# Layer 0 end: unsplit F32 products for projection and key fold, another layout of the folded queries

## The chip, the cores and the metric

One Trainium2 chip, 8 cores, each with its own copy of the program and its own share of the tokens at the end. The time is that of the slowest core in device microseconds; it is the median of the executions shown. TensorE is called PE, VectorE DVE, ScalarE ACT, GpSimd POOL and SyncE SP, as in the profile.

## The reference, cut to what matters

Two layers over 2048 tokens of width 256. In both, attention and a feed-forward part read the same normed input and are added to the residual.

```python
x = L0_attn_hidden_states
xn = _layernorm(x)
x = x + _L0_attn_ref(xn, ...) + _L0_ffn_ref(xn, ...)
xn = _layernorm(x)
x = x + _L1_attn_ref(xn, ...) + _L1_ffn_ref(xn, ...)
```

Layer 0 attention is linear: 16 heads of 16, `qp = elu(q) + 1`, `kp = elu(k) + 1`, `attn = qp @ (kp^T v) / (qp . sum(kp) + EPS)`, then `attn @ o_w.T + o_b`. Its feed-forward part is `silu(x @ w_gate) * (x @ w_up)` with 1024 inner columns; of each 4 neighbours the two with the largest magnitude are kept, and the result goes through `w_down`. Layer 1 has causal softmax attention with 16 heads of 128 and biases, and a mixture of 16 experts with 4 chosen per token, plus a shared expert.

## The kernel before

Every core computes layer 0 for all 2048 tokens, since all of them are keys in layer 1, and layer 1 for its own 256 tokens (`OWN`). Keys are never made: the own queries are multiplied with the key weights (the key fold, `qk = q Wk^T`), and the scores are `qk` times the normed tokens.

Precision: a product of F32 numbers is made of three fp32r products. Each operand is split into a high part (a copy that rounds to fp32r, by ACT) and a low part (the difference, by DVE or POOL), and `PARTS` lists high x high, high x low, low x high. `w0h`/`w0l` (called `wh`, `wl`) hold the parts of the weights, `xTh`/`xTl` those of the turned normed tokens, `qkh`/`qkl` those of the folded queries, `hsh`/`hsl` those of the kept inner activations. A few small products (`key_token_sum` L388, `values` L408) are made as one F32 product without splitting.

The work is written as one hand-ordered list of calls for each engine, with counting semaphores between the engines. Layer 0 is one program (`layer0`), layer 1 a second one (`attention_and_outputs`); between them all engines meet in a barrier, and SP can issue the second program's loads only behind it.

Layer 0 goes over 4 chunks of 512 tokens (`NCH`, `CH`). On PE, for each chunk: `turn` (transposes), `queries`, `keys`, then 8 pairs of `gate_up` (L444), and in two halves of 4 blocks each `down` (L465). From chunk 1 on, `down(n-1, 1)` and `project(n-1)` (L491) of the previous chunk stand between the pairs. `broadcast` spreads the reciprocal denominators, and `divide` (DVE L1004) multiplies them into the query features `qp`; ACT's `shares_hi` (L677) and POOL's `shares_lo` (L829) split the result for `project`, whose other operand `mos` is split as well. `project` adds to the same two PSUM banks as `down`; behind it DVE's `second_add` (L977) adds to the residual in `acc` and `second_statistics` (L982 to L987) takes the statistics of the second norm, ACT takes the root and applies the norm in `second_norm` (L665), after the core's own rows have been copied to `resid` (SP's `own`).

For the sparsity DVE makes `member` (L941, the product of gate and up), `compare` (L946), `count` (L956 to L960), `keep` (L966) and `kept_lo` (L971) for each group of 4 blocks; ACT makes `silu` (L634), `magnitude` (L645) and `kept_hi` (L654).

PSUM: banks 0 and 1 hold the sums of `down` and `project`. The other six are three pairs, given out in turn by the list `ring`; `pair_free` lets PE wait until the third last user of the pair has been read.

At the end of layer 0 come, on PE: `own_queries` (L515) for the core's own tokens of each chunk, `second_turn` (L501) and `key_fold` (L530), 4 heads each. The own queries are split into slots of `wh`/`wl` by ACT (L686) and DVE (L1011), the key weights by `key_weights_hi` (ACT L696) and `key_weights_lo` (POOL L834), and the folded queries by `key_fold_hi` (ACT L704) and `key_fold_lo` (DVE L1017). POOL's `normed` (L838, L840) splits the normed tokens. `first_scores` (L123) makes the first 512 columns of the first scores before the barrier; the second program goes on with L1366, adds the mask (L1373) and reduces (DVE L1680). The mask's bf16 copies (L1600, L1601) are made behind the barrier. The gate logits (L1416) wait for `wgl`, and that for loads whose last is `tie` (L1310).

## Time and profile before

| | us |
|---|---|
| runs | 588.44, 587.11, 587.69 |
| median of the runs | 587.69 |
| profiled execution | 588.88 |
| its span, slowest core (7) | 587.0 |
| spans of the 8 cores | 572.5 to 587.0 |
| PE busy | 555.2 (95%) |
| DVE busy | 340.6 (58%) |
| ACT busy | 298.9 (51%) |
| POOL busy | 137.6 (23%) |

Times in a timeline count from the core's first instruction. The time of an execution is a little longer than the span. A matmul's busy time is longer than its interval to the next one, as they are pipelined: what a row of matmuls costs is read from start to start. A wait in brackets names the instruction that ended it. The chain that ended last runs over PE for most of the span; from the start of the second program it goes over SP, the `tie` load, DVE's `wgl` and then PE.

### The profile page before, as it was taken

The numbers are of one execution on the slowest core, as the hardware profiler recorded it, in microseconds if no ns is written. First come the engines' busy times: TensorE is split into PE (matmuls) and PEld (weight loads), VectorE is DVE, ScalarE is ACT, GpSimd is POOL, SyncE is SP. The second block draws the span as 40 slices with busy tenths as digits, with TensorE's granted clock in tenths as the row PEclk, the third lists the DMA queues.
The fourth block names the chain that finished last, engine by engine and source line by source line (L and its number), as shares of the span: only waits on it lengthen the run. The fifth ranks groups of instructions, "written<-read, shape, count | busy, mean of one in ns | idle before, by whom it ended". The sixth has DMA issues, their size and how long they took to land.

```text
span 587.0 us, 9488 instructions; the slowest of 8 cores (572.5 to 587.0 us)
## 1 busy us (share of the span) xinstructions
PE 555.2 (95%) x3664; PEld 501.7 (85%) x3664; DVE 340.6 (58%) x675; ACT 298.9 (51%) x553; POOL 137.6 (23%) x78
## 2 busy tenths in 40 slices
PE   4889999999999989797999999999999999998998
PEld 3678878888889878676999999999989999998997
DVE  4854489798979896744444454444444445314454
ACT  2787743357364573642455444334444445565553
POOL 0148512110020112850011000000000000477883
PEclk9999999999999999887999999999999999999999
DMA  8701021000000000132011000000001000375882
GB/s 205 199 24 49 18 73 37 0 6 1 1 6 1 5 6 4 37 53 81 1 37 37 1 2 0 1 1 2 1 1 38 1 1 1 69 228 152 242 222 78
DMA packets 15854, 28.18 MB, mean 48 GB/s; under 512 B 2481, under 2 KB 9794, under 8 KB 15810
## 3 DMA queue, kind: packets, MB, share of 16 engines
q1 hardware_dynamic: 15810, 27.58, 17.4%
q8 instruction: 29, 0.48, 0.3%
q14 instruction: 15, 0.12, 0.1%
HBM read 27.03 MB, written 0.28 MB: 47 GB/s over the span
## 4 chain that ended last, share of the span: by engine, by line
PE 49%; DMA 3%; SPq 1%; ACT 1%; POOL 1%; DVE 1%; issue 0%; DVEq 0%; POOLq 0%
PE ps L1397 17%; PE ps L1366 15%; PE ps L1387 5%; PE ps L1478 5%; PE ps L1488 3%; DMA tie<-in_tie 1%; PE ps L1405 1%; DMA pr<-in_wexp 1%; DMA stg<-in_wo 1%; PE ps L1456 1%; POOL w0l L1673 1%; PE ps L1442 1%; SPq L1329 1%; ACT w0h L1581 1%; PE ps L1416 0%
## 5 line engine op out<-in xcount | busy, mean ns | idle before, releaser
L1680 DVE TENSOR_REDUCE mx<-ps 128x1 f32<-128x1024 f32 (+7 forms) x48 | 42.5, 910 | 105.8 <-PE ps L1366 100.3
L1673 POOL TENSOR_TENSOR w0l<-stg,w0h 128x768 fp32r<-128x768 f32 (+1 forms) x19 | 38.6, 2046 | 241.3 <-ACT w0h L1581 241.3
L1397 PE MATMUL ps<-w0h 128*128 128x256 f32 x272 | 78.2, 288 | 0.0
L1397 PE MATMUL ps<-w0h,w0l 128*128 128x256 f32 x272 | 76.9, 283 | 0.0
L1397 PE MATMUL ps<-w0l,w0h 128*128 128x256 f32 x272 | 76.9, 283 | 0.0
L1554 ACT ACTIVATE w0h<-ps 128x512 fp32r<-128x512 f32 x68 | 37.3, 596 | 64.7 <-PE ps L1387 64.5
L1366 PE MATMUL ps<-xTh,qkh 128*128 128x512 f32 (+2 forms) x158 | 62.0, 392 | 0.5 <-PEq L256 0.5
L1547 ACT ACTIVATE pr<-ps,nb 128x1024 f32<-128x1024 f32 (+7 forms) x48 | 41.1, 863 | 40.4 <-DVE nb L1690 33.5
L1366 PE MATMUL ps<-xTh,qkl 128*128 128x512 f32 (+2 forms) x158 | 58.1, 368 | 0.0
L1366 PE MATMUL ps<-xTl,qkh 128*128 128x512 f32 (+2 forms) x158 | 57.9, 367 | 0.0
L1710 DVE TENSOR_TENSOR w0l<-ps,w0h 128x512 fp32r<-128x512 f32 x68 | 43.9, 684 | 16.2 <-ACT w0h L1554 16.2
L444 PE MATMUL ps<-xTh,w0h 128*128 128x512 f32 x128 | 51.7, 404 | 1.0 <-DVE hh L941 1.0
L1397 PEld LDWEIGHTS ps<-w0h 128*128 128x128 f32 x272 | 52.2, 192 | 0.0
L1397 PEld LDWEIGHTS ps<-w0l,w0h 128*128 128x128 f32 x272 | 52.1, 192 | 0.0
L1397 PEld LDWEIGHTS ps<-w0h,w0l 128*128 128x128 f32 x272 | 52.0, 191 | 0.0
L444 PE MATMUL ps<-xTh,w0l 128*128 128x512 f32 x128 | 50.0, 390 | 0.0
L444 PE MATMUL ps<-xTl,w0h 128*128 128x512 f32 x128 | 50.0, 390 | 0.0
L1387 PE MATMUL ps<-ident,pr 128*128 128x128 f32 x272 | 37.0, 280 | 0.7 <-DVE w0l L1710 0.6
L465 PE MATMUL ps<-w0h,hsh 128*128 128x256 f32 x128 | 36.3, 283 | 0.5 <-DVE hsl L971 0.5
L1387 PEld LDWEIGHTS ps<-ident,pr 128*128 128x128 f32 x272 | 32.5, 144 | 4.6 <-issue 1.5
L465 PE MATMUL ps<-w0h,hsl 128*128 128x256 f32 x128 | 36.2, 283 | 0.0
L465 PE MATMUL ps<-w0l,hsh 128*128 128x256 f32 x128 | 36.2, 283 | 0.0
(248 smaller groups left out, 1473.9 us busy)
## 6 DMA issues: line engine op xcount, KB each, us to landing
pr<-in_wexp SPq DMA_DIRECT2D x13, 384.0 KB, 6.7
stg<-in_wexp SPq DMA_DIRECT2D x12, 384.0 KB, 5.2
stg<-in_w SPq DMA_DIRECT2D x6, 512.0 KB, 5.1
stg<-in_wk SPq DMA_DIRECT2D x4, 512.0 KB, 4.2
stg<-in_wv SPq DMA_DIRECT2D x4, 512.0 KB, 8.5
stg<-in_wo SPq DMA_DIRECT2D x4, 512.0 KB, 5.2
acc<-in_x SPq DMA_DIRECT2D x3, 512.0 KB, 11.3
cst<-ctab SPq DMA_DIRECT2D x11, 128.0 KB, 4.8
```

Source lines behind the costliest of these rows:

```text
L444: e = nc.tensor.matmul(ps[:, pair("gu", u) + g, :], w[a][:, o:o + P], x[b][:, k, cols(n)], start=c == 0, stop=c == 5)
L465: e = nc.tensor.matmul(ps[:, t // 2, (t % 2) * D:(t % 2 + 1) * D], hs[a][:, j, t * P:(t + 1) * P], w[b][:, o:o + D], start=s == 0 and t % ...
L1366: e = nc.tensor.matmul(flat(a, a + w), place(qk[x], j, g)[:, k, :], xT[y][:, k, tok:tok + w], start=n == 0, stop=n == 5 and not ends, skip ...
L1387: e = nc.tensor.transpose(ps[:, turned(c), k * P:(k + 1) * P], pr[i % 2][:, t * P:(t + 1) * P], ident[:])
L1397: e = nc.tensor.matmul(ps[:, 6 + u % 2, 0:D], pt[a][:, t, :], w[b][:, token_tile(t - at):token_tile(t - at) + D], start=t == at and k == 0 ...
L1478: e = nc.tensor.matmul(ps[:, bank(u), z * OWN:(z + 1) * OWN], ring[a][u % RING][:, c + k * P:c + (k + 1) * P], xo[b][:, k, :], start=i == ...
L1488: e = nc.tensor.matmul(ps[:, Y + t, 0:D], hp[a][:, u % HSLOTS, t * P:(t + 1) * P], ring[b][u % RING][:, W2:W2 + D], start=False, stop=u == ...
L1547: nc.scalar.activation(pr[i % 2][:, a:b], flat(a, b), ACT.Exp, bias=nb[:, i % 2, k:k + 1], scale=SCALE, accum_out=rs[:, i, x:x + 1]).then_ ...
L1554: nc.scalar.activation(pth[:, c * TC:(c + 1) * TC, :], ps[:, turned(c), :].rearrange("p (t x) -> p t x", x=P), ACT.Copy).then_inc(pt_hi, 1)
L1673: nc.gpsimd.tensor_tensor(b, staged(k), a.bitcast(F32), ALU.subtract).then_inc(w_lo, 1)
L1680: nc.vector.tensor_reduce(mx[:, i % 2, x:x + 1], flat(a, b), AX.X, ALU.max).then_inc(mx_rdy, 1)
L1710: nc.vector.tensor_tensor(ptl[:, c * TC:(c + 1) * TC, :], ps[:, turned(c), :].rearrange("p (t x) -> p t x", x=P), pth[:, c * TC:(c + 1) * ...
```

## The change

- `project` and `key_fold` multiply F32 tensors without splitting: `at32` (written by `divide`), `mo32`, `lq32` (own queries, written by ACT) and the key weights where they were loaded (`stg`). The splits of these four go: `shares_hi`/`shares_lo`, the low part of `mos`, `own_query_lo`, `key_weights_hi`/`key_weights_lo`. The fourth key weight load waits for `key_fold(0)`.
- `qkh`/`qkl` are laid out by half of the heads first; heads 0 to 7 lie in the upper half, which does not overlap `hsh`/`hsl`. So ACT's `key_fold_hi(0)` waits for the last `kept_lo` and no more for the last `down`.
- `queries`, `own_queries` and `down` go over the parts in the outer loop, and wait for a low part only at the products that read it.
- `key_fold(0)` stands ahead of `second_turn(2)`. ACT's root and norm of chunk 3 stand ahead of `key_fold_hi(1)`, with the own queries of chunk 2 between them.
- `member(1, 0)` and `member(1, 1)` stand ahead of and behind `count(1)`.
- `first_scores` makes 1024 columns, and the mask's bf16 copies are made ahead of the barrier.
- The k and v biases are loaded behind input chunk 1, on a semaphore of their own. POOL's `output_bias(2)` and `(3)` and its `normed` are moved back.

PE, behind the last `own_queries(1)`. Before (L515 own queries, L501 turn, L530 key fold), then the change (L521, L534 key fold, L507 turn, L476 `down`, L498 `project`):

```order
L515 MATMUL ps<-xTh,xol 128x512
L501 MATMUL ps<-ident,acc 128x128 x8
L530 MATMUL ps<-w0h 128x256
L530 MATMUL ps<-w0l,w0h 128x256
L530 MATMUL ps<-w0h,w0l 128x256
```

```order
L521 MATMUL ps<-xTl,xoh 128x512 x4
L534 MATMUL ps<-lq_96,stg 128x256 x8
L507 MATMUL ps<-ident,acc 128x128 x8
L476 MATMUL ps<-w0h,hsh 128x256 x16
L476 MATMUL ps<-w0l,hsh 128x256 x16
L476 MATMUL ps<-w0h,hsl 128x256 x16
L498 MATMUL ps<-mo_94,at_95 128x256 x8
```

The key fold's 24 products are now 8, of other operands, and stand ahead of the turn; in `down` the products with a low left operand are the last 16, and `project` has 8.

ACT, from the norm of chunk 2 to the barrier. Before:

```order
L665 ACTIVATE acc<-acc,nb_82,rstd 128x256 x4
L696 ACTIVATE w0h<-stg 128x1024
L686 ACTIVATE w0h<-ps,bq 128x512 x4
L654 ACTIVATE hsh<-hh_72 128x512 x4
L670 ACTIVATE xTh<-ps 128x512 x2
L704 ACTIVATE qkh<-ps 128x32x16 x4
L696 ACTIVATE w0h<-stg 128x1024 x2
L686 ACTIVATE w0h<-ps,bq 128x512 x2
L658 ACTIVATE rstd<-rstd 128x4
L665 ACTIVATE acc<-acc,nb_82,rstd 128x256 x4
L704 ACTIVATE qkh<-ps 128x32x16 x4
```

The change (L686 own queries, L661 `kept_hi`, L677 turned input, L695 key fold, L665 root, L672 norm, L787 and L788 the mask's copies):

```order
L686 ACTIVATE lq_96<-ps,bq 128x512 x2
L672 ACTIVATE acc<-acc,nb_84,rstd 128x256 x4
L695 ACTIVATE qkh<-ps 128x32x16 x4
L677 ACTIVATE xTh<-ps 128x512 x2
L695 ACTIVATE qkh<-ps 128x32x16 x4
L787 ACTIVATE czb<-causal 128x128
L788 ACTIVATE idb<-ident 128x128
L686 ACTIVATE lq_96<-ps,bq 128x512 x2
L695 ACTIVATE qkh<-ps 128x32x16 x4
```

The copies of the key weights (L696 of before) are gone, the root of chunk 3 now stands ahead of the own queries of chunk 2, and the norm right behind them.

DVE, between the comparison of group 1 and its `keep`. Before, then the change:

```order
L946 TENSOR_TENSOR win<-ab 128x512
L956 TENSOR_TENSOR cnt<-win 128x1024
L957 TENSOR_TENSOR cnt<-win 128x1024
L959 TENSOR_TENSOR cnt<-cnt,win 128x2x512
L960 TENSOR_TENSOR cnt<-cnt,win 128x1024
L941 TENSOR_TENSOR hh_71<-sg,ps 128x512
L966 SCALAR_TENSOR_TENSOR hh_72<-cnt,hh_72 128x512 x4
```

```order
L918 TENSOR_TENSOR win<-ab 128x512
L913 TENSOR_TENSOR hh_73<-sg,ps 128x512
L928 TENSOR_TENSOR cnt<-win 128x1024
L929 TENSOR_TENSOR cnt<-win 128x1024
L931 TENSOR_TENSOR cnt<-cnt,win 128x2x512
L932 TENSOR_TENSOR cnt<-cnt,win 128x1024
L913 TENSOR_TENSOR hh_73<-sg,ps 128x512
L938 SCALAR_TENSOR_TENSOR hh_74<-cnt,hh_74 128x512 x4
```

The two products of gate and up moved in front of the count and of `keep`.

The diff, cut to its core:

```diff
+LATE = ((0, 0), (1, 0), (0, 1))
...
-        m["qkh"], m["qkl"] = [nc.alloc_sbuf_tensor_at(n, [P, KT, NT, 2 * P], FR, offset=AT[n]) for n in ("qkh", "qkl")]
+        m["qkh"], m["qkl"] = [nc.alloc_sbuf_tensor_at(n, [P, 2, KT, NT, P], FR, offset=AT[n]) for n in ("qkh", "qkl")]
...
+def half_of(h):
+
+    return 1 - h // HG
...
 def first_scores(nc, m):
 
-    n = 0
-    for k in range(KT):
-        for a, b in PARTS:
-            qk, x = (m["qkh"], m["qkl"])[a], (m["xTh"], m["xTl"])[b]
-            nc.tensor.matmul(m["ps"][:, 0, :], qk[:, k, NT // 2 - 1, 0:P], x[:, k, 0:CH], start=n == 0, stop=n == KT * len(PARTS) - 1)
-            n += 1
+    for c in range(2):
+        n = 0
+        for k in range(KT):
+            for a, b in PARTS:
+                qk, x = (m["qkh"], m["qkl"])[a], (m["xTh"], m["xTl"])[b]
+                nc.tensor.matmul(m["ps"][:, c, :], qk[:, half_of(0), k, NT // 2 - 1, :], x[:, k, c * CH:(c + 1) * CH],
+                                 start=n == 0, stop=n == KT * len(PARTS) - 1 and c == 0, skip_group_check=True)
+                n += 1
...
+    mo32 = nc.alloc_sbuf_tensor_at("mo32", [P, KT, D], F32, offset=AT["w0h"] + OFF_Q * 4)
...
+    at32 = nc.alloc_sbuf_tensor_at("at32", [P, KT, CH], F32, offset=AT["w0h"] + (OFF_KV + CH) * 4)
...
+    lq32 = nc.alloc_sbuf_tensor_at("lq32", [P, 3, STAGE], F32, offset=AT["w0h"] + QW * 4)
...
-    ring += [("lq", 0), ("lq", 1), ("turn2", 2), ("qk", 0), ("qk", 2), ("lq", 2), ("qk", 4), ("qk", 6), ("turn2", 3), ("qk", 8), ("qk", 10), ("lq", 3), ("qk", 12), ("qk", 14)]
+    ring += [("lq", 0), ("lq", 1), ("qk", 0), ("qk", 2), ("turn2", 2), ("lq", 2), ("qk", 4), ("qk", 6), ("turn2", 3), ("qk", 8), ("qk", 10), ("lq", 3), ("qk", 12), ("qk", 14)]
...
-            sp.dma_start(bkv[:], d["bkv0"].partition_broadcast(P)).then_inc(b_in, 16)
             x_load(TC, 2 * TC, 2)
+            sp.dma_start(bkv[:], d["bkv0"].partition_broadcast(P)).then_inc(bk_in, 16)
...
-            sp.wait_ge(wk_hi, 1)
-            sp.wait_ge(wk_lo, 1)
+            sp.wait_ge(qk_ps, HW)
             key_weights(3)
...
             def queries(n):
                 pair_free("q", n)
-                if n == 0:
-                    pe.wait_ge(w_hi, 1)
-                    pe.wait_ge(w_lo, 1)
-                for h in range(KT):
-                    i = 0
-                    for k in range(KT):
-                        pe.wait_ge(xl_rdy, n * KT + k + 1)
-                        for a, b in PARTS:
+                for a, b in LATE:
+                    if n == 0 and (a, b) == (0, 0):
+                        pe.wait_ge(w_hi, 1)
+                    if n == 0 and (a, b) == (1, 0):
+                        pe.wait_ge(w_lo, 1)
+                    for h in range(KT):
+                        for k in range(KT):
+                            if (a, b) == (0, 0):
+                                pe.wait_ge(xh_rdy, n * KT + k + 1)
+                            if (a, b) == (0, 1):
+                                pe.wait_ge(xl_rdy, n * KT + k + 1)
                             o = OFF_Q + k * D + h * P
-                            e = nc.tensor.matmul(ps[:, pair("q", n) + h, :], w[a][:, o:o + P], x[b][:, k, cols(n)], start=i == 0, stop=i == 5)
-                            i += 1
-                    e.then_inc(q_ps, 1)
+                            e = nc.tensor.matmul(ps[:, pair("q", n) + h, :], w[a][:, o:o + P], x[b][:, k, cols(n)],
+                                                 start=(a, b, k) == (0, 0, 0), stop=(a, b, k) == (0, 1, KT - 1), skip_group_check=True)
+                        if (a, b) == (0, 1):
+                            e.then_inc(q_ps, 1)
...
-                pe.wait_ge(hs_lo, n * NI0 + 4 * s + 4)
-                for t in range(TC):
-                    c = 0
+                for a, b in PARTS:
                     for j in range(4):
-                        for a, b in PARTS:
+                        if a == 1:
+                            pe.wait_ge(hs_lo, n * NI0 + 4 * s + j + 1)
+                        for t in range(TC):
                             o = OFF_DN + (s * 4 + j) * D
                             e = nc.tensor.matmul(ps[:, t // 2, (t % 2) * D:(t % 2 + 1) * D], hs[a][:, j, t * P:(t + 1) * P], w[b][:, o:o + D],
-                                                 start=s == 0 and t % 2 == 0 and c == 0, stop=False, skip_group_check=True)
-                            c += 1
+                                                 start=(s, t % 2, a, b, j) == (0, 0, 0, 0, 0), stop=False, skip_group_check=True)
                 e.then_inc(y_ps, 1)
...
             def project(n):
 
-                pe.wait_ge(mo_lo, 1)
-                pe.wait_ge(at_hi, n + 1)
-                pe.wait_ge(at_lo, n + 1)
+                pe.wait_ge(mo_rdy, 1)
+                pe.wait_ge(at_rdy, n + 1)
                 for t in range(TC):
-                    i = 0
                     for h in range(KT):
-                        for a, b in PARTS:
-                            e = nc.tensor.matmul(ps[:, t // 2, (t % 2) * D:(t % 2 + 1) * D], ats[a][:, h, t * P:(t + 1) * P], mos[b][:, h, :],
-                                                 start=False, stop=t % 2 == 1 and i == 5, skip_group_check=True)
-                            i += 1
+                        e = nc.tensor.matmul(ps[:, t // 2, (t % 2) * D:(t % 2 + 1) * D], at32[:, h, t * P:(t + 1) * P], mo32[:, h, :],
+                                             start=False, stop=t % 2 == 1 and h == 1, skip_group_check=True)
                 e.then_inc(y_ps, 1)
...
             def key_fold(n):
-                pe.wait_ge(wk_hi, n + 1)
-                pe.wait_ge(wk_lo, n + 1)
-                pe.wait_ge(lq_hi, (n + 1) * QP)
-                pe.wait_ge(lq_lo, (n + 1) * QP)
+                pe.wait_ge(wk_in[n], 16)
+                pe.wait_ge(lq_rdy, (n + 1) * QP)
                 for h in range(n * HW, (n + 1) * HW):
                     if h % 2 == 0:
                         pair_free("qk", h)
+                    o, c = h % HW * D, h % HW * OWN
                     for k in range(KT):
-                        for i, (a, b) in enumerate(PARTS):
-                            o, c = WK[n] + (h % HW) * D + k * P, query_slot(n) + (h % HW) * OWN
-                            e = nc.tensor.matmul(ps[:, key_bank(h), k * D:(k + 1) * D], w[a][:, o:o + P], w[b][:, c:c + OWN], start=i == 0, stop=i == 2)
+                        e = nc.tensor.matmul(ps[:, key_bank(h), k * D:(k + 1) * D], stg[:, WKST[n], o + k * P:o + (k + 1) * P],
+                                             lq32[:, n % 3, c:c + OWN], start=True, stop=True)
                     e.then_inc(qk_ps, 1)
...
             own_queries(1)
+            key_fold(0)
             second_turn(2)
-            key_fold(0)
             down(3, 1)
...
-            key_weights_hi(0)
-            own_query_hi(0)
-            own_query_hi(1)
+            own_query(0)
+            own_query(1)
             kept_hi(2 * NCH - 1)
             second_input_hi(2)
             key_fold_hi(0)
-            key_weights_hi(1)
-            key_weights_hi(2)
-            own_query_hi(2)
             second_root(3)
+            own_query(2)
             second_norm(3)
             key_fold_hi(1)
-            key_weights_hi(3)
             second_input_hi(3)
             key_fold_hi(2)
-            own_query_hi(3)
+            act.wait_ge(causal_in, 16)
+            nc.scalar.activation(m["czb"][:], m["causal"][:], ACT.Copy).then_inc(m["c_bf"], 1)
+            nc.scalar.activation(m["idb"][:], ident[:], ACT.Copy).then_inc(m["c_bf"], 1)
+            own_query(3)
             key_fold_hi(3)
...
-            shares_lo(0)
-            for n in range(1, NCH):
-                shares_lo(n)
-                if n == 2:
-                    output_bias(3)
-            key_weights_lo(0)
-            key_weights_lo(1)
-            key_weights_lo(2)
+            for n in (2, 3):
+                pool.wait_ge(y_add, n - 1)
+                output_bias(n)
             pool.wait_ge(y_ps, 3 * NCH)
-            normed(0)
-            key_weights_lo(3)
-            normed(1)
-            pool.wait_ge(qk_ps, 3 * HW)
-            normed(2)
-            normed(3)
+            for n in range(NCH):
+                normed(n)
...
             def divide(n):
                 dve.wait_ge(zb_ps, n + 1)
-                a, b = qp[:, :, cols(n)], pair("bc", n)
-                nc.vector.tensor_tensor(a, a, ps[:, b:b + KT, :], ALU.mult).then_inc(at_rdy, 1)
-
-            def own_query_lo(n):
-                if n == 0:
-                    dve.wait_ge(c_in, 96)
-                for p in range(QP):
-                    dve.wait_ge(lq_hi, n * QP + p + 1)
-                    nc.vector.scalar_tensor_tensor(query_out(1, n, p), ps[:, pair("lq", n) + p, :], bq[:, p:p + 1], query_out(0, n, p).bitcast(F32),
-                                                   ALU.add, ALU.subtract).then_inc(lq_lo, 1)
+                if n:
+                    dve.wait_ge(y_ps, 3 * n)
+                else:
+                    dve.wait_ge(mo_ps, 1)
+                b = pair("bc", n)
+                nc.vector.tensor_tensor(at32[:], qp[:, :, cols(n)], ps[:, b:b + KT, :], ALU.mult).then_inc(at_rdy, 1)
...
             compare(1)
+            member(1, 0)
             count(1)
+            member(1, 1)
             for n in range(1, NCH):
-                member(n, 0)
+                if n >= 2:
+                    member(n, 0)
                 keep(2 * n - 1)
-                member(n, 1)
+                if n >= 2:
+                    member(n, 1)
                 kept_lo(2 * n - 1)
...
                         for x, y in PARTS:
-                            e = nc.tensor.matmul(flat(a, a + w), place(qk[x], j, g)[:, k, :], xT[y][:, k, tok:tok + w],
-                                                 start=n == 0, stop=n == 5 and not ends, skip_group_check=True)
+                            if (i, c) != (0, 1):
+                                e = nc.tensor.matmul(flat(a, a + w), place(qk[x], j, g)[:, k, :], xT[y][:, k, tok:tok + w],
+                                                     start=n == 0, stop=n == 5 and not ends, skip_group_check=True)
                             n += 1
                     if ends:
```

## Rows read from the trace of the kernel before

**Rows 1.** The view by core: span and mean granted TensorE clock.
```profile
core 5: 572.5 us, clock 0.997
core 7: 587.0 us, clock 0.985
```

**Rows 2.** Timeline of PE, core 7: start us, us, instruction, idle time before it and what ended it.
```profile
121.49 0.50 PE L444 MATMUL ps<-xTh,w0h 128*128 128x512 f32 x1 [0.98 <-DVE hh L941]
...
218.38 0.36 PE L530 MATMUL ps<-w0h 128*128 128x256 f32 x1 [2.10 <-DVE w0l L1011]
...
221.99 0.36 PE L465 MATMUL ps<-w0h,hsh 128*128 128x256 f32 x1 [0.51 <-DVE hsl L971]
...
238.25 0.69 PE L501 MATMUL ps<-ident,acc 128*128 128x128 f32 x3 [1.53 <-DVE w0l L1011]
...
240.99 0.55 PE L530 MATMUL ps<-w0h 128*128 128x256 f32 x1 [1.13 <-DVE qkl L1017]
...
250.11 0.36 PE L530 MATMUL ps<-w0h 128*128 128x256 f32 x1 [1.83 <-DVE w0l L1011]
```

**Rows 3.** Start of the second program: SP's timeline, chain that ended last, PE's timeline.
```profile
256.38 0.34 SPq L1306 DMA_DIRECT2D wg<-in_wg  x1
...
258.92 7.21 DMA tie<-in_tie
...
267.66 0.25 PE L1416 MATMUL ps<-wgh,xoh 128*128 128x16 f32 x1 [3.12 <-DVE wgl L1811]
```

**Rows 4.** Three stretches: busy PE, PEld, DVE, ACT, POOL; granted clock; DMA share; GB/s.
```profile
240.00:244.00 4.00, 3.01 (x14) 3.04 (x15) 3.61 (x7) 3.44 (x8) 2.01 (x1) 0.61 0.00 0
...
252.00:256.00 4.00, 4.00 (x20) 3.51 (x18) 2.41 (x4) 1.80 (x3) 2.65 (x2) 0.69 0.01 2
...
268.00:272.00 4.00, 4.00 (x21) 3.90 (x21) 1.75 (x5) 0.84 (x2) 0.00 (x0) 0.52 0.14 57
```

**Rows 5.** Timeline of PE: split products (L491) and unsplit ones (L388), with what follows.
```profile
59.74 3.62 PE L388 MATMUL ps<-ks,xn 128*128 128x256 f32 x16
63.01 0.58 PE L444 MATMUL ps<-xTh,w0h 128*128 128x512 f32 x1
...
110.66 0.28 PE L491 MATMUL ps<-w0h 128*128 128x256 f32 x1
...
113.54 0.40 PE L444 MATMUL ps<-xTh,w0h 128*128 128x512 f32 x1
```

**Rows 6.** The start: DVE's timeline, and the stretch of 8 to 14 us.
```profile
13.72 1.41 DVE L880 BATCH_NORM_STATS2 bst<-acc 128x6 f32<-128x256 f32 x4 [1.99 <-DMA acc<-in_x]
...
8.00:14.00 6.00, 5.33 (x15) 3.94 (x16) 3.34 (x9) 1.82 (x3) 0.00 (x0) 1.00 0.99 265
```

**Rows 7.** Timeline of ACT: shares of chunk 0, and the last stretch.
```profile
105.20 1.06 ACT L677 ACTIVATE w0h<-qp 128x1024 fp32r<-128x1024 f32 x1 [3.51 <-DVE qp L1004]
...
216.08 2.17 ACT L654 ACTIVATE hsh<-hh 128x512 fp32r<-128x512 f32 x4
...
236.97 2.08 ACT L665 ACTIVATE acc<-acc,nb,rstd 128x256 f32<-128x256 f32 x4 [0.83 <-DVE nb L994]
238.95 2.02 ACT L704 ACTIVATE qkh<-ps 128x512 fp32r<-128x512 f32 x4
```

**Rows 8.** Timelines of DVE and POOL in the last stretch, and `keep` of group 6.
```profile
191.01 2.50 DVE L966 SCALAR_TENSOR_TENSOR hh<-cnt,hh 128x512 f32<-128x512 bf16 x4
...
212.09 4.71 DVE L966 SCALAR_TENSOR_TENSOR hh<-cnt,hh 128x512 f32<-128x512 bf16 x4
...
231.05 1.21 DVE L977 TENSOR_TENSOR acc<-acc,ps 128x1024 f32<-128x1024 f32 x1
...
234.15 1.75 DVE L987 TENSOR_SCALAR rstd<-mv 128x4 f32<-128x4 f32 x1
...
212.73 2.92 POOL L834 TENSOR_TENSOR w0l<-stg,w0h 128x1024 fp32r<-128x1024 f32 x1 [11.30 <-ACT w0h L696]
...
236.93 2.36 POOL L840 TENSOR_TENSOR w0l<-acc,w0h 128x1024 fp32r<-128x1024 f32 x1
```

117 lines of the change are left out of this document (43 added, 74 removed).

## The prediction

> **What bounds the kernel now.** I read first the view by core, then the page, then TensorE's timeline for its idle stretches, then the other engines around each of them.
>
> The view by core [rows 1] shows 587.0 us for the slowest core and 572.5 for the fastest. Both do the same work, and the page has PE busy for 95% of the span and on the path wherever it is not waiting. So two things can change the time: PE's work, and the places where PE stands still. What the other engines lose matters only there.
>
> PE's timeline for core 7 names these places. Inside layer 0 there is one, 0.98 us before the gate and up product at 121.49. At the end of layer 0 there are five: 2.10, 0.51, 1.53, 1.13 and 1.83 us [rows 2]. The reader should see that five of the six wait for the low part of a split, which VectorE makes after ScalarE has made the high part. Then the second program begins: SyncE issues its first load at 256.38, the `tie` table takes 7.21 us, and PE's gate logits start at 267.66 after 3.12 us of standing still [rows 3]. That interval, 11.28 us, hangs on a DMA that can't be issued before the end of layer 0.
>
> The clock is the third thing. After such gaps the granted clock falls from the 2.4 to the 1.2 GHz level: 0.61 of full in 240 to 244, 0.69 in 252 to 256, 0.52 in 268 to 272 [rows 4]. The first two lost (0.39 + 0.31) x 4 = 2.8 us of clock.
>
> **What an unsplit product costs.** The change replaces three fp32r products by one F32 product in `project` and `key_fold`. Both forms are in the trace [rows 5]. 24 fp32r products of 128x256 start at 110.66 and the next work at 113.54: 2.88 us, 0.12 each, 0.36 for a triple. 16 F32 products of the same shape start at 59.74 and the next work at 63.01: 3.27 us, 0.204 each; by their own busy time (3.62 less the last one's tail) 0.216. I take 0.21. A call of `project` or of `key_fold` (8 triples) then costs 1.7 instead of 2.88: 1.2 us less, eight times.
>
> The Trainium skill speaks against this. FP8 and Floating Point Precision, TensorE Precision Notes, says that true FP32 takes four passes through the array. By that rule an unsplit product would cost more than the split triple, and this part of the change would lose time. The F32 row shows fewer than two fp32r intervals, so the sum goes by the row.
>
> **The change part by part** (times on core 7's axis of before).
>
> *Start.* The k and v biases (128 x 512 F32, 256 KB) are loaded after chunk 1 of the input instead of ahead of it, and VectorE no longer waits for them before chunk 1's statistics. Those statistics waited 1.99 us for the input, and the queues moved 265 GB/s then [rows 6]: chunk 1 lands 256 KB / 265 = 1.0 us earlier. Query products with the low parts last start as soon as the high part is there (some 0.4 us sooner for chunk 0, where PE's clock is low), but the first of the two outputs is now finished after 10 of 12 products instead of 6, which delays ScalarE's two reads by about 0.3 us each time they are waited for. Between 0 (what follows is bound by other loads) and 1.7 I take -1.0. The biases are needed only at 24 us.
>
> *The wait at 121.49.* It is for `member(1,4)`, behind compare, count, keep and split of group 2. The head of this chain was late since `shares_hi(0)` stood in ScalarE's queue at 105.20 for 1.06 us, ahead of the SiLU that VectorE waited for [rows 7]. It waited for the division, so it held back everything behind it. Now ScalarE has no shares to split, and the chain starts some 2.5 us sooner. The reordering of `member(1,0)` and `member(1,1)` moves nothing by itself: VectorE does the same work before the division. The gap goes: -1.0. Next in line is `member(n,4)` in chunks 2 and 3, where PE now arrives 1.2 us sooner; there the trace has no gap before, VectorE has idle time between its members, and I leave it covered.
>
> *`project` for chunks 0 to 2:* 3 x 1.2 = -3.5. The ScalarE and GpSimd halves of the splitting (1.06 us in the row of 105.20, and as much again or more on GpSimd) are not on the path there, and cost nothing when removed. The division gains a wait for the previous `project`, which is always issued before; nothing queues behind it.
>
> *Last stretch, 215.25 to 256.38.* Step by step:
> 1. PE does `key_fold(0)` (1.7) and the turn of chunk 2 (8 transposes of 128 columns, 0.9) in the time when it waited before. The last `down` waits only for the high parts of group 7. ScalarE makes them from 216.08 in 2.17 us, as before [rows 7], so it starts at 218.35 instead of 221.99: -3.6. The low parts follow in time. VectorE is free for them at 214.5, because `keep` took 4.71 us at 212.09 beside GpSimd's key weight split (212.73 for 2.92) and takes 2.50 without it (191.01) [rows 8], and because the own queries' low parts are gone from its queue.
> 2. `down` takes 5.8 and `project` 1.7: its end is 225.9 (before 230.7).
> 3. VectorE's add and statistics take 3.1 (231.05 to 234.15 [rows 8]) to 229.3, plus 0.8 for the instruction that waited 1.6 us beside GpSimd at 234.15; GpSimd's `normed` is again beside it. With the root on ScalarE: 230.35. The own queries of chunk 2 (PE 225.9 to 228.6) are copied after that, two at about 0.65 (estimate; ScalarE's copies of [rows 7] take 0.54 and carry no bias): 231.7. PE waits here for 3.0 us, more than before: the price of the norm that comes first.
> 4. `key_fold(1)` to 233.4. ScalarE: norm 2.08 to 233.75, fold copies 2.02 to 235.75 (the durations of 236.97 and 238.95 [rows 7]), input copies 2 x 0.54 to 236.8.
> 5. VectorE's low parts follow each copy by 0.8. They free the banks for `key_fold(2)`, which ends at 237.5, when the last own queries can start: 240.3.
> 6. Their copies end at 241.2, `key_fold(3)` 243.0, then 12 first scores at 0.23 (twice the columns of a product of 0.12; the second six are new here): 245.9. Barrier 0.3: 246.2.
>
> So 256.4 becomes 246.2, -10.2, with PE at the full clock. It will not have it throughout: there are gaps of 3.0 and 1 us in this chain as there were before. The 2.8 us that before lost to the clock are the upper row-based price for one such stretch; I take +2.2, as half of the chain waits for ScalarE and not for PE. Its bounds are 0 and 5. Together -8.0.
>
> *Second program.* The six scores that moved ahead of the barrier were done while the table was on its way, so they gain nothing: PE only waits longer for the logits (5 to 6 us instead of 3.12), and the 11.28 us stay. After the longer wait the low clock may last a little longer: +0.3. The rest of the attention and the outputs have the same instructions; the new layout of the folded queries changes only strides.
>
> *Sum:* -1.0 - 1.0 - 3.5 - 8.0 + 0.3 = -13.2 us. The profiled execution took 588.88 us for its span of 587.0, 1.2 us above the median of the runs (587.69). I apply the sum to the median: **574.5 us**.
>
> **The rivals.**
>
> *The clock and the hand-overs take more.* With the clock low for 5 us of the last stretch, and the logits' longer wait adding 1.5 us: -13.2 + 2.8 + 1.2 = -9.2, **578.5**. For it: [rows 4]. Against: the chain waits for ScalarE for half of its length.
>
> *The last stretch runs warm, and the start gives 1.7:* -13.2 - 2.2 - 0.7 = -16.1, **571.6**.
>
> *The unsplit products are slow, and the kernel gets slower.* The form of a product could cost four fp32r intervals, 0.48 us, here, with a query block or staged weights as operands. Then 64 of them cost 64 x (0.48 - 0.21) = 17.3 us more than in the sum: **591.8**. It decides from 0.21 + 13.2 / 64 = 0.42 us a product. Against it stands [rows 5], with both operands F32 and the same shape. This is also the time that the rule of four passes in the Trainium skill (FP8 and Floating Point Precision, TensorE Precision Notes) would give.
>
> *The barrier is not PE's.* If GpSimd's `normed` (a cast and a subtraction of 2.36 us [rows 8], some 3.4 together, four times behind the last `project`) or the copies to the residual tile ended last, the gain of the last stretch would shrink. By the sum GpSimd ends near 240, so it would take 6 us of delay; I give it no case of its own.
>
> **How the numbers follow.** Forecast 0.62, more clock loss 0.22, warm 0.12, slow products 0.04. A measurement of this kernel tells 0.2%, 1.2 us, from no change. The first three cases are all faster by more than that, but for their far ends: faster 0.95, same 0.01, slower 0.04. The range goes from 569.5 (warm, and one core less hit by its late loads) to 580.0 (clock loss with its bound of 5). The cases are for the slowest core, whose place changes: cores differ by 14.5 us through such losses [rows 1].
>
> **What the profile of the changed kernel would show.** F32 products of `project` and `key_fold` at 0.21 us from start to start. No gap near 120 us. The last `down` right behind the turn of chunk 2, with a gap under 0.6 us. A gap of some 3 us before `key_fold(1)`, put down to ScalarE. SyncE's first load of the second program about 13.5 us before 256.38. The logits 9 to 12 us behind it, with PE idle for over 4 us. It would be wrong if that load came later than 247, or if the way from it to the end changed by over 2 us.

## The result, and the profile after

The changed kernel takes **583.4 us** (median of 4 runs, 582.36 to 583.75), the kernel before 587.49 beside it: ratio 0.9937, 95% interval 0.991 to 0.9963. It is faster, by 4.1 us where 13.2 were forecast, and lies outside the range (569.5 to 580.0). The profiled execution took 583.75 for a span of 582.0. Medians here are over all executions of a kernel; the ratios leave disturbed ones out, so the two can differ.

The view by core, slowest and fastest, against [rows 1]:

```profile
core 0: 582.0 us, clock 0.993
...
core 7: 569.0 us, clock 1.000
```

The slowest core gained 5.0 us, the fastest 3.5, and the slow one is now another.

The page's first part comes first: busy time, share of the span, and number of instructions of each engine.

```profile
PE 555.0 (95%) x3600; PEld 498.6 (86%) x3600; DVE 331.0 (57%) x666; ACT 291.5 (50%) x545; POOL 118.1 (20%) x70
```

ACT, POOL and DVE have less to do, since the splits are gone (298.9, 137.6 and 340.6 before). PE did not: 555.2 before, 555.0 now, where 8 calls at 1.2 us should have made it 9.4 less. The count tells why. Before, the page has 3664 matmuls. The change replaces 192 fp32r products by 64 F32 ones, which would be 128 fewer; the page has 64 fewer. So 64 products left 128 records.

PE's groups by line, core 7 (busy us, mean ns of one, idle time before), say the same:

```profile
L534 PE MATMUL ps<-lq,stg 128*128 128x256 f32 x64 | 14.6, 381 | 2.2 <-DVE qkl L985 1.1 <-issue 1.0
L498 PE MATMUL ps<-mo,at 128*128 128x256 f32 x64 | 14.5, 379 | 0.0
```

`key_fold` (L534) issues 32 products, `project` (L498) 32, and each line has 64. PE's timeline of core 7 gives the price:

```profile
108.48 3.62 PE L498 MATMUL ps<-mo,at 128*128 128x256 f32 x16
111.74 0.58 PE L455 MATMUL ps<-xTh,w0h 128*128 128x512 f32 x1
112.16 0.39 PE L455 MATMUL ps<-xTl,w0h 128*128 128x512 f32 x1
...
213.54 3.61 PE L534 MATMUL ps<-lq,stg 128*128 128x256 f32 x16
216.99 1.04 PE L507 MATMUL ps<-ident,acc 128*128 128x128 f32 x8
217.78 2.16 PE L476 MATMUL ps<-w0h,hsh 128*128 128x256 f32 x16
...
223.62 3.62 PE L498 MATMUL ps<-mo,at 128*128 128x256 f32 x16
226.88 1.28 PE L521 MATMUL ps<-xTh,xoh 128*128 128x512 f32 x4
...
229.84 3.61 PE L534 MATMUL ps<-lq,stg 128*128 128x256 f32 x16
...
236.23 1.97 PE L534 MATMUL ps<-lq,stg 128*128 128x256 f32 x8 [1.13 <-DVE qkl L985]
...
243.74 3.69 PE L534 MATMUL ps<-lq,stg 128*128 128x256 f32 x16 [1.04 <-issue]
247.08 0.58 PE L134 MATMUL ps<-xTh,qkh 128*128 128x512 f32 x1
```

From start to start a `project` call takes 3.26 us, `key_fold(0)` and `(1)` 3.45, `key_fold(2)` and `(3)` 3.34, not 1.7; a call of 8 split triples took 2.88 [rows 5]. An unsplit product costs 0.41 to 0.43 us, a triple 0.36. A part of the price stands behind the call: the first product after an unsplit `project` has its successor 0.42 us later (111.74 to 112.16), where after the split call of the kernel before it was 0.23. With it an unsplit `project` call costs 3.45 as well, 0.57 more than the split one.

The reader should see what was there to be seen before. In [rows 5] the row of L388 has x16. `key_token_sum` has 2 x 4 = 8 products a call (its loops run over `KT` and `TC`). I took the row's count for the number of products, and so halved the price.

The second program starts earlier, by less than forecast (SyncE's queue, then PE, core 7):

```profile
250.44 0.33 SPq L1270 DMA_DIRECT2D wg<-in_wg  x1
...
255.76 1.29 POOL L1627 TENSOR_TENSOR resid<-resid,bo 128x512 f32<-128x512 f32 x1 [2.73 <-DMA tie<-in_tie]
256.56 0.54 DVE L1773 TENSOR_TENSOR wgl<-wg,wgh 128x32 fp32r<-128x32 f32 x1 [1.39 <-ACT wgh L1569]
257.25 0.25 PE L1381 MATMUL ps<-wgh,xoh 128*128 128x16 f32 x1
```

The first load is 5.9 us earlier than in [rows 3] (4.9 in the mean over the cores), not 13.5.

**The kernel by stretches.** The slowest core changes from run to run, so I compare means over the 8 cores of one profile: the start of the first key token sum, from there to the first own queries, from those to the end of the last product of layer 0, and from there to the end of the span. Of the stretch from the own queries to that end, the column "of it clock" says what the granted clock took: its length times 1 less its mean granted clock, in the mean over the cores. The last column is the mean span over the cores and over the executions that the ratio uses, with their number (for the kernel before, those beside cheap). The table holds the experiments too; the names are theirs.

| kernel | first sum | to own queries | to end of layer 0 | of it clock | rest | mean span |
|---|---|---|---|---|---|---|
| before | 38.22 | 171.89 | 45.73 | 3.2 | 325.2 | 579.1 (16) |
| changed | 36.80 | 172.39 | 42.07 | 0.0 | 324.5 | 575.6 (4) |
| after_again | 36.31 | 172.41 | 42.06 | 0.0 | 323.3 | 574.3 (9) |
| after_third | 37.37 | 172.38 | 42.05 | 0.0 | 323.1 | 575.0 (8) |
| fold_twice | 36.60 | 172.39 | 53.77 | 0.0 | 322.8 | 585.1 (4) |
| cheap | 35.95 | 166.85 | 36.97 | 1.9 | 324.2 | 564.0 (4) |
| cheap_half | 37.29 | 166.86 | 35.42 | 1.5 | 323.1 | 563.4 (4) |
| p_split | 36.96 | 171.73 | 42.11 | 0.6 | 324.6 | 574.4 (11) |
| f_split | 36.29 | 172.38 | 49.63 | 4.9 | 325.7 | 584.8 (7) |
| both_split | 36.75 | 171.70 | 49.48 | 5.1 | 322.9 | 581.1 (8) |
| both_split_turn | 37.38 | 171.70 | 48.26 | 4.7 | 323.4 | 580.3 (6) |
| one_half | 37.72 | 172.40 | 40.69 | 0.0 | 324.8 | 573.0 (6) |
| best1 | 36.60 | 171.69 | 41.17 | 1.1 | 322.0 | 571.5 (6) |
| best1_again | 36.96 | 171.72 | 40.96 | 0.9 | 322.5 | 571.4 (6) |
| bias_first | 37.41 | 172.39 | 42.28 | 0.2 | 321.0 | 573.7 (4) |
| best2 | 38.08 | 171.71 | 40.75 | 0.6 | 323.8 | 572.7 (8) |
| down_old | 37.14 | 172.38 | 42.27 | 0.2 | 321.8 | 574.5 (9) |
| turn_first | 37.03 | 172.40 | 42.10 | 0.0 | 322.4 | 574.5 (5) |
| norm_late | 36.96 | 172.41 | 42.04 | 0.0 | 321.9 | 573.8 (4) |
| q_old | 36.63 | 172.39 | 42.30 | 0.2 | 324.0 | 575.7 (9) |

The way to the own queries repeats within 0.04 us for the same code, so tenths count there. The stretch to the end of layer 0 repeats as well only where its clock does. In the three profiles of the changed kernel the clock falls on none of the 24 cores (42.0 to 42.1 us each); in bias_first, down_old and q_old it falls on one of eight, which takes 43.8 us and moves the mean by 0.2. The first sum has a spread of 0.5 (its extremes are 1.8 apart in the changed kernel and its variants), the rest varies by up to 4 us, with no relation to the edit.

The clock is most of what this stretch gained. It fell by 3.66 us against the kernel before, and 3.2 of that is clock that is no longer lost. The rest nearly cancels. An estimate from the rows of core 7: waits of 7.1 us [rows 2] became 2.2, clock 3.3 less (0.08 x 41, row below), five dearer calls some 3.0 more, six more scores 1.4 more. That makes -3.8; the core's stretch fell by 4.2. The prediction had only some 0.6 us of clock come back (2.8 lost before, 2.2 after).

### The profile page after: what moved, and what is told of

Same layout as the page of the kernel before. It is cut to its first block, busy times and chain, and to the rows that moved or that the text cites. A ratio compares the mean times of both kernels' runs of the same rounds, so it can differ in the third digit from the quotient of the medians.

```text
span 582.0 us, 9323 instructions; the slowest of 8 cores (569.0 to 582.0 us)
## 1 busy us (share of the span) xinstructions
PE 555.0 (95%) x3600; PEld 498.6 (86%) x3600; DVE 331.0 (57%) x666; ACT 291.5 (50%) x545; POOL 118.1 (20%) x70
## 4 chain that ended last, share of the span: by engine, by line
PE 46%; DMA 6%; SPq 1%; DVE 1%; issue 1%; ACT 1%; DVEq 0%; ACTq 0%
PE ps L1362 17%; PE ps L1331 16%; PE ps L1352 5%; DMA stg<-in_wexp 3%; DMA pr<-in_wexp 2%; PE ps L1421 2%; PE ps L1407 2%; PE ps L1443 2%; PE ps L1370 1%; DMA tie<-in_tie 1%; SPq L1293 1%; PE ps L1453 1%; PE ps L1381 0%; PE ps L1338 0%; ACT w0h L1546 0%
## 5 line engine op out<-in xcount | busy, mean ns | idle before, releaser
L1443 PE MATMUL ps<-xoh,w0h 128*128 128x256 f32 x100 | 29.2, 292 | 5.5 <-issue 2.8
L641 ACT ACTIVATE sg<-ps 128x512 f32<-128x512 f32 x32 | 19.1, 596 | 29.1 <-PE ps L455 28.6
L1331 PEld LDWEIGHTS ps<-xTh,qkl 128*128 128x128 f32 x156 | 29.6, 190 | 4.7
```

What stands on the lines that cost most here:

```text
L641: nc.scalar.activation(sg[:, i % 2, :], ps[:, pair("gu", u), :], ACT.Silu).then_inc(sg_rdy, 1)
L1331: e = nc.tensor.matmul(flat(a, a + w), place(qk[x], j, g)[:, k, :], xT[y][:, k, tok:tok + w], start=n == 0, stop=n == 5 and not ends, skip ...
L1443: e = nc.tensor.matmul(ps[:, bank(u), z * OWN:(z + 1) * OWN], ring[a][u % RING][:, c + k * P:c + (k + 1) * P], xo[b][:, k, :], start=i == ...
```

## The experiments

**fold_twice: what does a product cost?** The products of `key_fold` are each issued twice.

```
+for twice in range(2):
     e = nc.tensor.matmul(ps[:, key_bank(h), ...], stg[...], lq32[...], start=True, stop=True)
```

> The changed kernel, with each of the 32 unsplit products of key_fold issued twice (the second overwrites the first with the same values, so nothing is left out). Theory A, an unsplit product of 128x256 costs 0.41 us, and the trace shows each as two matmul records of 0.20 to 0.21: a key_fold call goes from 3.3 to 6.5 us, the line shows 128 records where the changed kernel has 64, and as PE sets most of this stretch the time rises by 11 to 13.5 us, to about 595. Rival B, a product costs 0.21 and is one record, and the missing gain went into waits of the last stretch: a call goes up by 1.7 us, the time by at most 6.7, to 590 or less.

Measured 592.88 us, ratio 1.0102 (1.007 to 1.0134). PE's group and timeline, core 7:

```profile
L535 PE MATMUL ps<-lq,stg 128*128 128x256 f32 x128 | 28.4, 380 | 1.0 <-issue 1.0
```

```profile
216.93 7.07 PE L535 MATMUL ps<-lq,stg 128*128 128x256 f32 x32
223.84 0.38 PE L507 MATMUL ps<-ident,acc 128*128 128x128 f32 x2
```

64 products, 128 records, 6.91 us for 16 products: 0.432 each. The last stretch grew by 11.7 us (42.07 to 53.77), more than the 6.7 that the rival allowed. Theory A holds for the product, the records and the stretch; the time rose by 9.5 us (592.88 against 583.4), less than its 11 to 13.5.

**cheap: was that the only error?** To get calls as short as forecast, 6 of 8 products of each call read only the upper half of their operands' words, as bf16. The precision of these products is that of bf16.

```
-  ... stg[:, WKST[n], o + k * P:o + (k + 1) * P], lq32[:, n % 3, c:c + OWN]
+  a, b = stg[:, WKST[n], o + k * P:o + (k + 1) * P], lq32[:, n % 3, c:c + OWN]
+  if h % HW:
+      a, b = a.bitcast(BF16)[:, 1::2], b.bitcast(BF16)[:, 1::2]
```

and in `project` the same with `if t:`.

> The changed kernel, with 6 of the 8 products of each call of project and key_fold made by the upper halves of their operands' words, read as bf16, and so with that precision; the other 2 stay F32. This gives a call about the time that the prediction assumed, by an estimate from other rows: 2 x 0.41 + 6 x 0.12 = 1.5 us instead of 3.3, where the prediction had 1.7. It tests the rest of the prediction's sum. Theory A, the price of the product was the only thing wrong: the way from the first key token sum to the own queries falls from 172.4 to 167.2 us (three calls), the stretch from the own queries to the end of layer 0 from 42.1 to about 36 (the sum had 38.1 with the clock's loss, at 1.7 a call), with a wait of some 3 us on TensorE before key_fold(1); the time comes to 573 to 576. Rival, the last stretch hangs on ScalarE and VectorE and the cheap product would have been hidden there: it falls by less than 3 us, and the time stays above 577.

Measured 571.36 us, ratio 0.9759 (0.9707 to 0.981). PE's timeline, core 7:

```profile
208.24 1.70 PE L540 MATMUL ps<-lq,stg 128*128 128x256 f32 x10
209.78 1.03 PE L510 MATMUL ps<-ident,acc 128*128 128x128 f32 x8
211.42 2.17 PE L476 MATMUL ps<-w0h,hsh 128*128 128x256 f32 x16 [0.60 <-ACT hsh L666]
...
221.57 1.70 PE L540 MATMUL ps<-lq,stg 128*128 128x256 f32 x10
...
224.66 0.73 PE L510 MATMUL ps<-ident,acc 128*128 128x128 f32 x2 [1.38 <-ACT acc L677]
...
227.94 3.15 PE L540 MATMUL ps<-lq,stg 128*128 128x256 f32 x10 [1.13 <-DVE qkl L990]
230.84 1.18 PE L524 MATMUL ps<-xTh,xoh 128*128 128x512 f32 x4
...
234.89 1.78 PE L540 MATMUL ps<-lq,stg 128*128 128x256 f32 x10 [1.04 <-issue]
```

A call takes 1.54 us (10 records: 2 x 2 for F32, 6 for bf16). The way to the own queries shrank by 5.04 us against the kernel before (forecast 1.0 + 3.5 = 4.5, with calls 0.16 longer than these), the last stretch by 8.76 (forecast 8.0), the mean span by 15.1 against the 13.2 of the sum. So the price was the step that failed, and the rest of the sum comes out in total, though not in each of its steps: the wait of 3 us ahead of `key_fold(1)` is not there, and the time is below the 573 to 576 expected. The rival, that the last stretch would hide a cheap call, falls: the stretch fell by 5.1 us against the changed kernel, of the 9.2 that five calls take less.

At 227.94 `key_fold(2)` takes 2.90 us for the same ten records, and the granted clock shows why (stretches, core 7: busy PE, PEld, DVE, ACT, POOL; clock; DMA share; GB/s):

```profile
208.00:224.00 16.00, 14.67 (x100) 12.76 (x98) 10.22 (x22) 7.80 (x16) 4.79 (x4) 1.00 0.03 6
224.00:240.00 16.00, 12.29 (x54) 8.78 (x55) 8.65 (x14) 11.07 (x24) 9.02 (x6) 0.89 0.10 32
```

The 0.11 x 16 = 1.8 us lost to the clock, after the waits (1.9 in the mean over the cores), stand beside the +2.2 that the sum had. In the changed kernel the same stretch has none (213 to 256, core 7):

```profile
213.00:256.00 43.00, 40.05 (x213) 34.17 (x212) 22.09 (x40) 22.50 (x41) 16.32 (x13) 1.00 0.12 32
```

The clock stays at the 2.4 GHz level there, on core 0 too. That it stays because the dear products fill the waits is argued from the comparison: the clock falls on 7 of 8 cores in cheap, and on some in p_split, where calls are shorter. The kernel before, core 7, from the end of its own queries:

```profile
215.00:256.00 41.00, 33.73 (x216) 30.37 (x214) 27.81 (x46) 21.42 (x37) 21.27 (x12) 0.92 0.06 15
```

**p_split: is the split triple better for `project`?** In `project`, and with it ACT's `shares_hi` and POOL's `shares_lo` back; that of chunk 0 stands behind the SiLUs.

```
-  matmul(..., at32[:, h, ...], mo32[:, h, :])
+  for a, b in PARTS:
+      matmul(..., ats[a][:, h, ...], mos[b][:, h, :])
...
+  magnitude(n, 3)
+  if n == 1:
+      shares_hi(0)
```

> The changed kernel with project alone split back into 8 fp32r triples a call (so ScalarE makes the shares' high part and GpSimd the low part again, the one of chunk 0 behind the SiLUs 1 to 3 of chunk 1 and not ahead of them). Theory A (unsplit product 0.41 us, triple 0.36): a project call falls from 3.27 to 2.88, three of them on the path for chunks 0 to 2, the fourth partly: 1.2 to 1.6 us faster than the changed kernel, about 582. Rival B (unsplit product 0.21): 3.5 us slower than the changed kernel, about 587. Rival C: the split of the shares brings the gap at 120 us back (1 us), which leaves the time where it is, 583 to 584.

581.75 us, ratio 0.9927 (0.9897 to 0.9956). The way to the own queries is 0.66 us shorter than in the changed kernel; Rival B is out by its sign. It is half of the 1.2 us that three calls give: a wait of 0.70 us on POOL's low part of the shares came in (PE, core 7, at 108.64), which is Rival C's wait at another place. The whole time is not to be told from the changed kernel's (ratios 0.9937, 0.9942 and 0.9956).

The last stretch is the same in the mean (42.11), but on no core: five cores have 41.5 us, 0.6 less than in the changed kernel, and three have 43.2. On those three the clock fell behind the wait ahead of `key_fold(2)`. PE's timeline and the granted clock of 224 to 244, first core 0, then core 7:

```profile
236.77 3.69 PE L538 MATMUL ps<-lq,stg 128*128 128x256 f32 x16 [1.13 <-DVE qkl L1003]
240.11 1.28 PE L525 MATMUL ps<-xTh,xoh 128*128 128x512 f32 x4
224.00:244.00 20.00, 17.76 (x96) 14.90 (x94) 10.38 (x22) 10.22 (x21) 13.51 (x8) 1.00 0.10 30
...
234.32 5.38 PE L538 MATMUL ps<-lq,stg 128*128 128x256 f32 x16 [1.14 <-DVE qkl L1003]
239.34 1.27 PE L525 MATMUL ps<-xTh,xoh 128*128 128x512 f32 x4
224.00:244.00 20.00, 17.49 (x79) 14.12 (x78) 10.47 (x22) 10.41 (x21) 13.44 (x8) 0.91 0.10 30
```

The same call takes 3.34 us on core 0 and 5.02 on core 7. So the 0.6 us that the shorter fourth `project` gives are lost again in the mean: a gain ahead of a wait was paid back in clock. It is not one bad profile: with `project` alone split (p_split, best1 twice, best2) the clock fell in this stretch on 15 of 32 cores, and on 3 of 80 in the ten profiles with both unsplit at the full price.

**f_split, both_split, both_split_turn: what do the missing splits of the key fold give?** `key_fold` in triples, with the splits of the own queries (ACT, DVE) and of the key weights (ACT, POOL).

```
-  matmul(..., stg[:, WKST[n], ...], lq32[:, n % 3, c:c + OWN])
+  for a, b in PARTS:
+      matmul(..., w[a][:, o:o + P], w[b][:, c:c + OWN])
...
   keep(2 * NCH - 1)
+  own_query_lo(0)
+  own_query_lo(1)
   kept_lo(2 * NCH - 1)
```

> The changed kernel with key_fold alone split back (32 fp32r triples, with the key weights and the own queries split by ScalarE, GpSimd and VectorE as before; the order of PE's steps, key_fold(0) ahead of the turn of chunk 2, stays). Theory A: each key_fold call 3.3 to 2.88 on PE, 1.6 us less, but the splits come back into the queues of ScalarE, GpSimd and VectorE just where PE waits for them, so key_fold(0) and the norm of chunk 3 come later; the second program starts 1 to 4 us later than in the changed kernel, 584.5 to 587.5. This is what the unsplit form buys: no split, not a cheaper product. Rival B (unsplit product 0.21): 32 x 0.15 = 4.8 us of PE more as well, 588 or more. Rival D, the splits are hidden: 1.6 us faster than the changed kernel, 582.

> The changed kernel with both project and key_fold split back: what is left of the change are the LATE order of the parts, the order of the members, the layout of the folded queries, the second six first scores, the bias load and the masks' casts. Theory A: p_split and f_split add up, so 1.2 to 1.6 us less than f_split, 583 to 586. Rival B: 588 to 592, slower than the kernel before.

f_split took 594.33 us (ratio 1.0086, 1.005 to 1.0123), both_split 588.42 (1.0027, 1.0004 to 1.005). Both times lie in Rival B's ranges, but its price does not: the first split call of f_split takes 2.95 us on core 7, and the unsplit one takes 3.45. The last stretch became 7.6 us longer, not 1 to 4: I had the direction and too small a size. PE's waits and DVE's and POOL's rows, f_split, core 7:

```profile
216.48 0.36 PE L542 MATMUL ps<-w0h 128*128 128x256 f32 x1 [2.97 <-DVE w0l L1020]
237.02 0.69 PE L512 MATMUL ps<-ident,acc 128*128 128x128 f32 x3 [1.72 <-DVE w0l L1020]
...
250.18 0.36 PE L542 MATMUL ps<-w0h 128*128 128x256 f32 x1 [2.07 <-DVE w0l L1020]
```

```profile
210.20 4.70 DVE L971 SCALAR_TENSOR_TENSOR hh<-cnt,hh 128x512 f32<-128x512 bf16 x4
214.82 2.71 DVE L1020 SCALAR_TENSOR_TENSOR w0l<-ps,bq,w0h 128x512 fp32r<-128x512 f32 x4
```

```profile
210.84 2.91 POOL L838 TENSOR_TENSOR w0l<-stg,w0h 128x1024 fp32r<-128x1024 f32 x1 [48.66 <-ACT w0h L703]
```

Each wait is for the own queries' low parts. `keep` takes 4.70 us with POOL's key weight split beside it. In the changed kernel, without the split, the same four instructions take 2.50 (DVE, core 7):

```profile
210.39 2.50 DVE L938 SCALAR_TENSOR_TENSOR hh<-cnt,hh 128x512 f32<-128x512 bf16 x4
```

The waits are not all of it. The clock is lost behind them (core 7, the whole stretch):

```profile
212.00:262.00 50.00, 41.50 (x249) 36.77 (x248) 31.84 (x50) 25.62 (x44) 24.95 (x16) 0.93 0.07 18
```

By the table the clock takes 4.9 us of the 7.6 in the mean over the cores; the waits, less what the cheaper calls give, are the other 2.7. In both_split the two edits add up in both stretches (171.70 and 49.48), and the time is above the 583 to 586 expected.

Then the order alone, both split and the turn of chunk 2 ahead of `key_fold(0)`:

> Project and key_fold split back, and the turn of chunk 2 ahead of key_fold(0) again, as in the kernel before. With both split back and key_fold(0) first, the stretch from the first own queries to the end of layer 0 took 49.5 us in the mean over the cores, against 45.7 in the kernel before. Theory A: key_fold(0) waits for the own queries' low parts, and everything behind it on TensorE waits too, so the order is good only without the split; with the turn ahead, the stretch is back at 45.7 + 1.4 (the second six scores) = 47.1, and the time at about 585.5. Rival: the order of the parts in the own queries and in down costs here, and the stretch stays above 48.5.

Ratio 1.0016 (0.9981 to 1.0052); the stretch is 48.26. That is between the two forecasts (47.1, and above 48.5). The turn explains 1.2 of the 2.4 us. The 1.1 left over 45.73 + 1.4 stand beside 1.5 us more lost to the clock than in the kernel before (4.7 and 3.2), so no order of steps is needed for them; why more clock was lost was not tried.

**one_half: six scores across the barrier.**

```
-for c in range(2):
+for c in range(1):
...
-if (i, c) != (0, 1):
+if True:
```

> The changed kernel with only the first six first scores ahead of the barrier. Theory A: layer 0 ends 1.4 us earlier (the way from the first own queries to its end 42.06 us in the mean over the cores becomes 40.7) and the second program keeps its length, its first load being what it waits for: 1.4 us faster than the changed kernel, 582. Rival: the second program gets 1.4 us longer (324.6 becomes 326.0, mean over the cores), and the time stays at 583.4.

580.2 us, ratio 0.9874 (0.9853 to 0.9894), beside bias_first with 0.9892. Layer 0 ends 1.38 us sooner (42.07 to 40.69); the rest (324.8) is within what it varies by, and can't decide. The way from the start of PE's last product to the gate logits can, in part: in the mean over the cores it is 10.0 us in the four profiles with six scores ahead (9.8 to 10.2) and 9.5 in ten with twelve (9.0 to 9.8; the changed kernel's three, fold_twice, p_split, bias_first and those that change one order). PE's wait for the logits shrank from 2.2 to 1.2 us in the same profiles, as it does not wait on every core. So some 0.5 of the 1.4 us come back. The prediction had half of this argument in its second program: the six scores gained nothing ahead of the barrier. They cost 1.4 us there, and some 0.9 in all.

**bias_first, q_old: the start.** The bias load ahead of chunk 1 again; and the query products by output again.

```
+sp.dma_start(bkv[:], ...).then_inc(bk_in, 16)
 x_load(TC, 2 * TC, 2)
-sp.dma_start(bkv[:], ...).then_inc(bk_in, 16)
```

> The changed kernel with the k and v biases loaded ahead of chunk 1 of the input again. Theory A: this load is what made the first key token sum start at 36.8 instead of 38.2 us in the mean over the cores; without it the start is 1 us later (37.8) and the time 1 us longer. Rival: the start comes from the order of the query products alone, and the first key token sum stays at 36.8.

> The changed kernel with the query products of layer 0 by output again, high and low parts together, and so with a wait for all low parts ahead of each. Theory A: 0.3 to 0.5 us later at the first key token sum (36.8 becomes 37.2), and nothing else. Rival: ScalarE's first read of the queries, which the new order delays, gains more than that, and the start is earlier.

The first sum starts at 37.41 in bias_first and at 38.08 in best2, which has the same edit; before it was 38.22. In the 17 profiles with the load behind chunk 1 it is 36.87 in the mean, from 35.95 to 37.72, so bias_first alone would not tell. Nearer to the load the two groups are apart: VectorE's statistics of chunk 1 start at 13.7 us before, 12.9 in bias_first and 13.4 in best2, and at 10.8 to 11.5 in the other 17 (means over the cores). So the load gives some 2 us there, and about 1 us is left of it at the first sum, but in the time it could not be seen (580.91, ratio 0.9892, 0.9866 to 0.9918). q_old has 36.63, inside the spread: the order of the query products does nothing that I can measure (583.59, ratio 0.9945).

**down_old, turn_first, norm_late: the order in the last stretch.** `down` by output tile with all its low parts waited for; `second_turn(2)` ahead of `key_fold(0)`; ACT's `own_query(2)` ahead of `second_root(3)`.

```
+second_turn(2)
 key_fold(0)
-second_turn(2)
```

```
+own_query(2)
 second_root(3)
-own_query(2)
 second_norm(3)
```

> The changed kernel with the order of the products in down undone (by output tile again, each with its three parts, and one wait for all low parts ahead). Theory A: down(3, 1) then waits for the low parts of group 7, which VectorE gives some 1 to 2 us after the turn of chunk 2: a wait of 1 to 2 us before it, 1 to 2 us slower than the changed kernel, of which the waits behind it may hide a part. Rival: key_fold(0) with its dear products now covers that wait, and nothing changes (within 0.5 us in the mean over the cores).

> The changed kernel with the turn of chunk 2 ahead of key_fold(0) again. Theory A: key_fold(0) needs no low parts any more and covers the time in which ScalarE and VectorE finish group 7 and the residual's chunk 2; with the turn first TensorE waits 1 to 2 us for the sum of chunk 2 or its banks, and the stretch from the own queries to the end of layer 0 goes from 42.1 to 43 to 44 us (mean over the cores). Rival: chunk 2 has been ready for long, the turn runs at once, and its copies on ScalarE come earlier: no change within 0.5 us.

> The changed kernel with the own queries of chunk 2 copied by ScalarE ahead of the root of the norm of chunk 3 (the norm itself stays behind them). Theory A (the prediction's step 3): the norm is what the chain waits for, so its delay by the two copies delays the last turn, but key_fold(1) starts sooner; TensorE has waits of 1.1 and 1.0 us there now, and the stretch changes by less than 1 us. Rival: the norm first is where the gain of the last stretch comes from, and it gets 1 to 2 us longer.

Ratios 0.9923, 0.9936 and 0.9933. The stretch is 42.27, 42.10 and 42.04, against 42.07 (the 0.2 of down_old are the clock of one core): none of the three orders matters with dear products. Theory A of down_old and of turn_first falls, their rivals hold. With turn_first, `key_fold(0)` starts 0.87 us later and `down` at about the same time. norm_late changes the stretch by less than 1 us, as its Theory A has it.

**cheap_half**, cheap with one_half:

> The kernel with 6 of 8 products of project and key_fold in bf16 halves (lower precision of these products), and only six first scores ahead of the barrier. Theory A: 1.4 us less before the barrier and nothing given back behind it: 570, mean span 562.6. Rival: with the cheaper end of layer 0 TensorE's wait for the logits is what bounds the start of the second program in both, which is the same statement with the six scores in that wait; if so they gain the same 1.4. It fails if the mean span stays at 564.0.

569.88 us, ratio 0.9731 (0.9706 to 0.9756), against 0.9759 in cheap. PE ends layer 0 1.55 us sooner; the mean span fell by 0.6, not by 1.4. With cheap calls and six scores fewer PE is no longer the last at the barrier. PE, DVE and SyncE, core 7:

```profile
240.54 0.40 PE L134 MATMUL ps<-xTh,qkl 128*128 128x512 f32 x1
...
239.54 2.48 DVE L990 TENSOR_TENSOR qkl<-ps,qkh 128x512 fp32r<-128x512 f32 x4 [3.67 <-ACT qkh L700]
...
242.32 0.33 SPq L1275 DMA_DIRECT2D wg<-in_wg  x1
```

VectorE's last low parts end at 242.02, PE's last product at 240.94. In the mean over the cores the first load is issued 1.78 us after the start of PE's last product, 0.65 in cheap. So 1.1 of the 1.5 us are taken back at once: in this form the rival of the prediction holds that the barrier is not PE's, with VectorE in place of GpSimd.

**best1, best2: what beats both kernels.** best1 is p_split with one_half, best2 the same with bias_first.

> The changed kernel with project split back into fp32r triples and with only the first six first scores ahead of the barrier, as before the change (the other six are issued by the second program again). Theory A: the split project gives 0.7 us (the way from the first key token sum to the own queries was 172.39 us in the mean over the cores in the changed kernel and 171.72 with project split back), and six scores of 0.23 us fewer on the path at the end of layer 0 give 1.4 us, since they run while the first table is on its way: about 2 us faster than the changed kernel, 581, ratio to the kernel before 0.989. Rival: the second program waits for something else than its first load, so that the six scores are paid there: 582.5.

> The changed kernel with project split back, only six first scores ahead of the barrier, and the k and v biases ahead of chunk 1 of the input again. With the biases loaded first, the changed kernel took 580.9 where it was expected to lose 1 us. Theory A, the order of that load doesn't matter and the better ratio was the chip's: the same as without this edit, ratio 0.985, mean span 571.5. Rival, the biases behind chunk 1 of the input cost something (a wait of the k and v products for their biases): 1 to 2 us faster, ratio 0.982.

best1 took 578.61 (0.9851, 0.9829 to 0.9873). best2 took 580.78 (0.991, 0.9879 to 0.9941) beside after_again:

> The changed kernel as it is, beside the others on the same chip, since the runs on other chips stood to the kernel before in ratios up to 0.004 apart. Both theories: 583.4 us, ratio 0.9937 within its interval of 0.991 to 0.9963; mean span over the cores 575.6.

with 583.0 (0.9942, 0.9911 to 0.9973). The last pair ran side by side:

> Project split back and six first scores. Theory A: 0.7 + 1.4 = 2.1 us faster than the changed kernel beside it (mean span over the cores), ratio to the kernel before 0.990. Rival: the 0.9851 holds, so that the edits gain something behind layer 0 as well, 4 us against the changed kernel.

> The changed kernel, beside the run before it. Both theories: ratio to the kernel before 0.994, mean span over the cores 574 to 576.

best1_again 578.89 us, ratio 0.9888 (0.9869 to 0.9908); after_third 582.46, ratio 0.9956 (0.9938 to 0.9974). The mean spans are 571.4 and 575.0: 3.6 us, of which layer 0 shows 0.7 + 1.1. What the other 1.8 us are is not settled; they are in the columns that vary. best1 beats both kernels with every product in F32 or in three parts. It does so although the split `project` costs the clock again, on 5, 4 and 3 of the 8 cores in best1, best1_again and best2 (41.8 us against 40.1 on the others).

## Why the prediction was wrong

**The step that failed** is "What an unsplit product costs": "16 F32 products of the same shape ... 0.204 each ... I take 0.21". They were 8 products with two records each. The sum priced the 64 products at 64 x 0.21 = 13.4 us; they take 4 x 3.26 + 2 x 3.45 + 2 x 3.34 = 26.6, and a little more behind the calls. On the way to the own queries that is 3 x 1.6 = 4.7 of the 5.0 us that the stretch fell short (171.89 + 0.50 instead of 171.89 - 4.5). In the last stretch 5 calls, 8.3 us dearer than 5 x 1.7, cost 4.3 against the forecast; the rest fills waits that cheap shows, and the clock is not lost.

That the kernel is still 4 us faster is in part luck. In the mean over the cores 3.2 us are clock that came back in the last stretch, and the sum had most of that stay lost.

**Against the rivals.** The slow-products rival had the right cause, with 0.48 us a product and the kernel slower by 4. Its point of decision, 0.42, was worked out as if each us were on the path. The measured 0.41 to 0.43 is at that point, where the rival's rule gives no change; the kernel is 4 us faster, since a part of the products covers waits and the clock is not lost. "The F32 row shows fewer than two fp32r intervals" came from the misread count, and so the evidence against this rival was none. By the same row, read rightly, it shows 3.4 intervals of an fp32r product (0.409 / 0.12). The warm rival had the clock of the last stretch right, since none is lost there, and its time wrong by the price.

The Trainium skill (FP8 and Floating Point Precision, TensorE Precision Notes) says four passes for true FP32. The runs agree in kind, with a smaller number: 3.4 to 3.6 intervals of an fp32r product.

**Point by point.**

- Start, -1.0: measured -0.9 to -1.9 at the first sum in the three profiles of the changed kernel, -1.4 in the mean of 17; of it about 1 is the bias load's, and the order of the query products gives none that shows.
- The wait at 121.49, -1.0: gone; PE runs through without a wait from 115.91 to 121.95, and on all 8 cores from the first sum to the own queries (0.97 us before).
- `project`, -3.5: the wrong price, +1.2 for the three calls themselves and some 0.5 for the products behind them. With the wait that makes +0.7; the table has +0.50.
- Last stretch, -8.0: -3.7 by the table, of it -3.2 clock; -8.8 in cheap. `keep` without POOL beside it took 2.50 us, as step 1 said, and no wait stands ahead of the last `down` (0.60 us in cheap).
- In step 3 I had `key_fold(1)` wait 3 us for the own queries of chunk 2. It reads those of chunk 1. No wait is there, neither in the changed kernel nor in cheap. The waits are ahead of the last turn (1.4 us in cheap), of `key_fold(2)` and of `key_fold(3)`, 1.1 and 1.0 in both. This second wrong step did not show in the sum: with the cheaper calls the stretch comes out within 0.8 us.
- Clock, +2.2: none lost in the changed kernel, 1.8 in cheap on core 7 and 1.9 in the mean.
- Second program: the logits came 6.8 us behind the first load on core 7 with no wait of PE, where I forecast 9 to 12 and over 4; on cores 0 and 1 PE waited 1.9 and 2.3 us, and the mean over the cores is 8.7 (10.1 before). The table's load landed sooner than the 7.21 us of [rows 3] (3.3 us on core 7). Why was not tried. The way from the last product to the end did not change by anything that stands out of its 4 us of variation.

## What to carry to other kernels

Before a row's duration is divided by its count, compare the count with the loop bounds in the code: an F32 product of 128x256 leaves two records, an fp32r or bf16 product one, and an F32 transpose one; the page's total shows it as well. Leave an operand unsplit for the work of splitting it and for the waits on its low part, not for TensorE: an unsplit product costs 0.05 to 0.07 us more than three fp32r products, so it pays where TensorE waits for a split (here `key_fold`, 7.6 us) and loses where it doesn't (`project`, 0.7 us on the way to the own queries). A wait costs more than its length when the granted clock falls behind it: some two thirds of the 7.6 us were clock. So look at the granted clock on every core, and not only at the waits of one, before a gain ahead of a wait is counted. Work that runs in the shadow of a load behind a barrier should stay there as far as the engine still waits, and which engine ends the stretch is to be read again after each change.

## What the runs showed of the hardware

- An F32 product of 128x256 takes 0.408 us in `project` and 0.418 to 0.431 in `key_fold`, two records each; an F32 transpose of 128x128 leaves one (L507, 8 transposes, x8). A product of 128x256 in bf16, read with a stride of two, takes (1.54 - 2 x 0.431) / 6 = 0.11 us, as much as one in fp32r. Behind a `project` call of F32 the next product (128x512) has its successor 0.42 us later, behind one of fp32r 0.23.
- DVE's product of F32 and bf16 takes 2.50 us for four alone and 4.70 beside POOL's subtraction, again in f_split.
- The same ten records took 1.54 us at the full clock and 2.90 in a stretch whose granted clock is 0.89 in the mean, after PE's waits. In p_split the same call took 3.34 us on core 0 and 5.02 on core 7 of one execution.
- Of the last stretch of layer 0 the granted clock took 0.0 us on all 24 cores of the changed kernel's profiles, 1.7 on 3 of 8 cores in p_split, and 3.4 to 6.8 in f_split.
- With equal code in layer 0 the stretch of 172 us repeats within 0.04 us in the mean over the cores, and so does that of 42 us where no core loses clock, while the part with the layer 1 loads varies by up to 4 us between profiles.
